# A software-unrolled recurrence: twelve time steps per turn of the engines' loop in place of four

### What is the reference?

```python
def _run_layer(x_seq, Wx, Wh, b):
    gx = jnp.einsum('btd,dg->btg', x_seq, Wx) + b      # 5 gates of 256
    gx = jnp.swapaxes(gx, 0, 1)
    def step(carry, gx_t):
        h, c, m = carry
        g = gx_t + h @ Wh
        i = sigmoid(g[:, 0*H:1*H]); f = sigmoid(g[:, 1*H:2*H])
        c_tilde = tanh(g[:, 2*H:3*H]); o = sigmoid(g[:, 3*H:4*H])
        m_new = tanh(g[:, 4*H:5*H])
        c_new = f * c + i * c_tilde
        h_new = o * tanh(c_new) + m_new
        return ((h_new, c_new, m_new), h_new)
    ...                                                # scan over 126 steps
h1 = _run_layer(x, Wx0, Wh0, b0)
h2 = _run_layer(h1, Wx1, Wh1, b1)
return h2 @ Wfc + bfc
```

### What does the change do?

The number of steps in a turn becomes a constant, 12, for the three engines that use `wave`. The loop then has (126 - 8) // 12 = 9 turns, which do the steps 8 to 115, and the steps 116 to 130 are straight code. The buffer index stays the step number modulo four. The loop of GpSimd is not touched.

```diff
+        UNROLL = 12
+
         def wave(eng, both):
 
             for t in range(2 * BEHIND):
                 both(t, t % 4)
-            with eng.Fori(2, SEQ // 4) as i:
-                for u in range(4):
-                    both(i * 4 + u, u)
-            for t in range(SEQ // 4 * 4, SEQ + BEHIND + 1):
+            turns = (SEQ - 2 * BEHIND) // UNROLL
+            with eng.Fori(0, turns) as i:
+                for u in range(UNROLL):
+                    both(i * UNROLL + 2 * BEHIND + u, u % 4)
+            for t in range(2 * BEHIND + turns * UNROLL, SEQ + BEHIND + 1):
                 both(t, t % 4)
```

### What did one profiled run look like?

One profiled execution on the slowest core, in us unless ns is written; L12 is line 12 of the kernel. 1 busy time (PEld: TensorE's weight loads), 2 busy tenths in 40 slices (PEclk: granted clock), 3 DMA queues, 4 the chain that ended last, 5 costly groups with the idle time before them and its releaser, 6 DMA issues.

```text
span 990.0 us, 44477 instructions
## 1 busy us (share of the span) xinstructions
PE 848.9 (86%) x17325; PEld 671.5 (68%) x17325; DVE 722.6 (73%) x2945; ACT 508.5 (51%) x1642; POOL 336.8 (34%) x532
## 2 busy tenths in 40 slices
PE   4868879678888887987899999999999999997684
PEld 1446655335545545545489999999999999975352
DVE  3359996856666555557889999999999999977043
ACT  0357887335544444445445555555555555554182
POOL 0147864046565555654001111111111111101553
PEclk7878998779999999999679999999999999997796
DMA  8520005211121122224400000000000000002313
GB/s 251 222 96 2 2 31 199 61 35 41 39 71 41 62 67 68 67 67 143 152 4 2 0 0 0 0 0 0 0 0 0 0 0 0 0 3 71 98 45 107
DMA packets 25014, 50.66 MB, mean 51 GB/s; under 512 B 7957, under 2 KB 15189, under 8 KB 24518
## 3 DMA queue, kind: packets, MB, share of 16 engines
q1 hardware_dynamic: 18454, 36.95, 11.2%
q0 software_dynamic: 6496, 12.84, 4.6%
HBM read 38.40 MB, written 11.38 MB: 50 GB/s over the span
## 4 chain that ended last, share of the span: by engine, by line
PE 68%; DVE 13%; issue 5%; ACT 4%; DMA 3%; another core or an unknown queue 3%; POOL 2%; SPq 0%; DVEq 0%; ACTq 0%; POOLq 0%
PE quad L1596 11%; PE quad L1603 9%; PE bank L1596 9%; PE bank L1603 8%; PE bank L1022 3%; PE quad L1032 3%; PE bank L1024 3%; PE bank L1023 3%; DMA area<-in_patches 2%; DVE area L788 2%; DVE area L783 2%; PE bank L538 2%; POOL x_scratch L1927 1%; PE bank L1043 1%
## 5 line engine op out<-in xcount | busy, mean ns | idle before, releaser
L1596 PE MATMUL quad<-post,area 128*128 128x32 f16 (+1 forms) x3760 | 176.5, 182 | 0.0
L1603 PE MATMUL quad<-post,area 128*128 128x16 f16 (+1 forms) x3760 | 175.0, 172 | 1.1 <-DVE post L1829 0.6
L1603 PEld LDWEIGHTS quad<-post,area 128*128 128x128 f16 x3760 | 144.7, 96 | 4.3 <-DVE post L1829 2.9
L1603 PE MATMUL bank<-post,area 128*128 128x16 f16 (+1 forms) x3130 | 135.3, 171 | 4.2 <-DVE post L1829 2.4
L1596 PE MATMUL bank<-post,area 128*128 128x32 f16 (+1 forms) x3130 | 138.6, 181 | 0.0
L1596 PEld LDWEIGHTS quad<-post,area 128*128 128x128 f16 x3760 | 137.5, 96 | 0.1
L1545 POOL COPY post<-post 128x32 f32 (+1 forms) x126 | 27.4, 217 | 312.3 <-DVE post L1836 312.3
L1738 ACT ACTIVATE post<-post 128x32 f32<-128x32 f32 x252 | 57.8, 229 | 131.9 <-DVE post L1804 131.9
L1603 PEld LDWEIGHTS bank<-post,area 128*128 128x128 f16 x3130 | 110.8, 96 | 5.8 <-DVE post L1829 2.9
L945 POOL DMA_INDIRECT y_scratch<-area x78 | 78.8, 1010 | 85.3 <-DVE area L1400 70.8
L1596 PEld LDWEIGHTS bank<-post,area 128*128 128x128 f16 x3130 | 106.6, 96 | 0.0
(11 more groups left out here) (346 smaller groups left out, 1937.8 us busy)
## 6 DMA issues: line engine op xcount, KB each, us to landing
w0s<-in_w SPq DMA_DIRECT2D x12, 768.0 KB
area<-in_rec SPq DMA_DIRECT2D x7, 640.0 KB
post<-y_scratch SPq DMA_DIRECT2D x8, 504.0 KB
area<-in_w SPq DMA_DIRECT2D x4, 768.0 KB
area<-in_f SPq DMA_DIRECT2D x2, 1024.0 KB, 7.0
area<-in_patches SPq DMA_DIRECT2D x1, 1653.8 KB
x_scratch<-post SPq DMA_DIRECT2D x1, 1472.0 KB, 7.8
area<-in_taps SPq DMA_DIRECT2D x1, 1458.0 KB
```

Source lines behind the costliest of these rows:

```text
L1596: mm = pe.matmul(chunk_at(l, q, m, first, operand.shape[1]), rec_w[:, w, 0, m * P:(m + 1) * P], operand, start=False, stop=False, skip_gro ...
L1603: mm = pe.matmul(chunk_at(l, q, m, first, operand.shape[1])[:, :, 0, :], rec_w[:, w, 1, m * P:(m + 1) * P], operand[:, :, 0, :], start=Fal ...
```

### How fast was the old version?

| | value |
|---|---|
| median time | 985.41 us (three runs, 985.35 to 985.43) |
| the profiled execution's own time | 992.17 us |
| its span | 990.0 us |
| mean granted clock of TensorE over the span | 0.919 of full speed |
| TensorE busy, share of the span | 86% |
| VectorE busy | 73% |
| ScalarE busy | 51% |
| GpSimd busy | 34% |
| instruction queues q8 and q14, whole span | 42 packets, 0.69 MB and 22 packets, 0.18 MB |

### Faster or slower?

The edit cost 4.8% of the run time.

The changed kernel takes 1032.41 us (median of 10 runs, 1025.25 to 1037.33), the kernel before 985.42 us beside it: a ratio of 1.0477, 95% interval 1.0446 to 1.0508. It is slower by 47 us.

What follows compares the result with a forecast made beforehand. The prediction took TensorE's instruction stream to set the pace, with little slack. From 985.4 us it took off 2.2 for turn ends and added 17.6 for refetches at jumps: 1000.8 us, say 1001, range 988 to 1014.

Steps and rivals of the forecast that it cites:

- The pace of TensorE: In the loop: TensorE and its weight loads are busy for all of 12.00 us, VectorE for 10.97, leaving little slack.
- The turn's end: At the end of a turn: 0.11 us each, so nine turns in place of 29 save 2.2 us.
- The body does not stay: TensorE's loop body: grows from about 57 to 172 KB, so each of 8 jumps back finds its target gone.
- The price of a jump: At each jump back: TensorE waits 2.2 us for a request and one packet of 1.1 us, 17.6 us in all.
- Streaming as free: Behind each jump: code streams as it does in straight code, with no time added to the sum.
- The clock was left out: TensorE's clock behind the jumps: the prediction has no term for it and adds no time.
- The other engines' refetches: VectorE and ScalarE at the jumps: they jump at about the same moment, so their refetches mostly overlap; no time added.

### Why the prediction had the sign right and missed the time

The measured outcome is a loss of 47 us, and its main cause is that TensorE's loop body no longer stays beside the engine, so that all of its code is fetched again in every turn. A step has 112 matmuls and 112 weight loads of 64 bytes; four steps are 57 KB, twelve are 172 KB. With four steps in a turn no instruction packet moved between 560 and 840 us; with twelve, 79 packets of 16 KB did on q8, the instruction queue that carries TensorE's code, some twelve in each turn. TensorE's branch at the end of a turn took 0.21 us with four steps and takes 3.3 to 3.6 us at each of the eight jumps back with twelve. Given twelve steps alone, TensorE brought the whole loss (1042.7 us against 988.1); given four again, with the other engines at twelve, it took the loss away (988.9 us). With half of TensorE's recurrence matmuls left out, and so half the code per step, jumps over eight and over twelve steps fetched nothing, and the branch took 0.21 us again. Bodies of 58 and 88 KB stay, 115 and 172 KB do not: whether a body stays goes by its size in bytes, not by the number of steps or of jumps.

The recurrence, from the first to the last copy of a state by GpSimd, grew from 380.7 to 428.6 us, by 47.9. The split below is an estimate from the changed kernel's trace; a half step is half of a time step's work, 1.51 us in the kernel before.

| part | worked out from | us |
|---|---|---|
| stops of TensorE at 8 jumps back | 3.03 to 3.29 us each in its timeline | 25.0 |
| half clock, most of it behind the stops | 51.2 us at 0.5 in the clock's record, half steps of 1.81 in place of 1.51 us: 51.2 x (1 - 1.51 / 1.81) | 8.5 |
| code streamed in | the rest, over 110 more packets: 0.16 us each | 17.6 |
| turn ends that are gone | 29 x 0.11 us | -3.2 |

The last part is counted over all 29 turns, because the 8 that are left lie within the stops. The third is what is left over, and 6.6 of the 51.2 us lie within the stops, so the second is some 1 us too large. VectorE's timeline gives much the same split: the eight half steps across a jump lose 26.4 us against 1.51 each, the 25 others that touch the lower clock lose 6.7, and all others together take 14.7 us more than before, or 17.9 with the turn ends added back.

The prediction said 1000.8 us, 31.6 too little. By the table it lacks the 17.6 us of streamed code and the 8.5 us of half clock, both of which it put at nothing, and 7.4 us of the stops, which it put at 17.6 in place of 25.0; the turn ends gave back 1.0 us more than it took off. That is 32.5 us, as the recurrence of the two profiled executions grew by 0.9 us more than the median time. Step by step:

- **The pace of TensorE.** Its stream has no slack, the prediction said. That held: each stop shows in full in VectorE's waits and in the turn's length.
- **The turn's end.** 0.11 us each, 2.2 us to gain. No run shows this gain by itself, as every longer body with all of TensorE's code was fetched anew; even 29 turn ends, 3.2 us, would be small beside the loss.
- **The body does not stay.** The prediction took it from the absence of packets in the loop and the growth from 57 to 172 KB. The mechanism held for all eight jumps; where the limit lies, between 88 and 115 KB, only the runs showed.
- **The price of a jump.** The prediction took 2.2 us: a request and one packet, 1.1 us each. This term was too small: the stop is 3.1 us. In the trace the packet starts 1.0 to 1.2 us after the branch does and takes 0.9 to 1.1 us, as predicted, but the branch ends only 1.4 us after it has landed. 8 x 0.9 is 7 us of the miss. With eight steps in a turn the stop is 4.1 us, a microsecond more, and the trace shows where: another packet starts 0.1 to 0.8 us into the branch, and the one that the branch waits for takes 1.8 to 2.3 us in place of 1.0. Why it takes longer behind another was not tested.
- **Streaming as free.** The prediction let the code behind a jump stream in at no cost and gave no reason, and this is the step that failed most: 18 us. The kernel with no loop at all, whose code all streams, shows the cost by itself, at full clock and with no stop over 0.5 us: 1009.1 us against 988.1. The prediction's own first step could have warned: TensorE was busy for all of the time from 560 to 840 us, so any delay of its stream had to show. The fetch is not short of DMA time, as a packet takes 1.0 us and its code lasts over 3 us; why it still delays TensorE is not shown.
- **The clock was left out.** At each of the eight stops of 3 us the granted clock goes to 1.2 GHz for some us, and the half steps there take mostly 1.8 us in place of 1.51. TensorE sets the pace, so this is lost time, some 7 to 8 us in all. The Trainium skill, in "TensorE: Matmul & The Clock Gate", part 1, says that the gate follows how busy TensorE has recently been. The trace agrees for the stops (0.94 over a turn with such a stop, 1.00 in the loop before); one more such stretch, at 701 us, follows an idle time of 0.6 us only.
- **The other engines' refetches.** The prediction had VectorE and ScalarE refetch at the same time, hidden behind TensorE. From 560 to 840 us queue q8 alone moved anything, and with TensorE back at four steps nothing moved at all, though the other two still had turns of twelve: their bodies stayed, and their branches took under 0.07 us. This step was wrong, but it carried no time in the sum.

The Trainium skill's "Runtime: NRT & Kernel Launch", section "Instruction fetch mechanics", has TensorE's instruction store at 128 KiB, refilled in 16 KiB blocks in sequence, and says that a taken branch whose target isn't in the current window of two such pages waits for a fetch. The trace agrees with the 16 KB packets and with the wait (3.1 us). It does not agree with a window of two pages: bodies of 57, 58 and 88 KB jumped back with no fetch. By the size of the store alone a body of 115 KB should have stayed; it did not. The measurement decides: for TensorE's loop here the limit lies between 88 and 115 KB.

### What carries over to other kernels?

Before a loop is unrolled, work out its body in bytes for each engine (64 for each instruction, and a matmul with a fresh weight load is two). After it, look for instruction packets inside the loop, and at how long the branch at its end takes: as long as there are no packets, the body stays, and the turn's end costs 0.11 us here. A body that stops fitting loses three times: a stop at each jump, a fetch for each 16 KB of code, and TensorE's clock behind the stops; here the smaller of the two bodies that didn't fit lost more (91 us against 47), since it jumps more often and each stop was longer. VectorE and ScalarE, which have few instructions in a step, could be unrolled to twelve steps without loss (988.9 us against 988.1), but without gain either.

### What did the runs show of the hardware that was not expected?

- TensorE's loop bodies of 57, 58 and 88 KB ran with no packet on q8, the queue of TensorE's instructions; those of 115 KB (166 packets in the whole run, 4.1 us at each jump) and 172 KB (152 packets, 3.1 us) were fetched anew in every turn.
- The taken branch shows which it is: 0.21 to 0.25 us to code that stayed, 3.3 to 3.8 us (172 KB) or 4.3 to 4.8 us (115 KB) to code that was fetched.
- Code that streams in sequence, 5 GB/s on an otherwise idle DMA, still cost this stretch, in which TensorE had no idle time, 0.16 to 0.25 us for each 16 KB.
- With half the recurrence's matmuls left out the clock stayed at 1.2 GHz for nearly the whole recurrence (granted 0.50, TensorE busy for 76 of 100 us), and the kernel took 1009.9 us, longer than the one with all of them (993.4 us beside it, one run each): here leaving out work of TensorE went with a lower clock and lost time.
